# TensorE copies B to PSUM before it adds up C times h, in a selective-scan kernel

## The chip, the cores and the metric

The kernel runs on one core of one Trainium2 chip. The metric is the device time of one execution in microseconds (us). The core's engines work side by side, each through its own queue in order: TensorE (PE: matmuls; PEld: its weight loads), VectorE (DVE), ScalarE (ACT), GpSimd (POOL) and SyncE (SP: issues the DMAs). They wait for each other by semaphores.

## The reference

Two Mamba blocks (forward and backward in time) over x of 4 sequences x 2048 steps x 256 channels, a projection with residual and layer norm, then an expert layer (8 experts and a shared one, top 2) with residual and layer norm. What the change touches is the scan:

```python
def step(h, ins):
    x_t, dt_t, B_t, C_t = ins
    dA = jnp.exp(dt_t[..., None] * A)
    h = dA * h + (dt_t * x_t)[..., None] * B_t[:, None, :]
    y = jnp.einsum('bdn,bn->bd', h, C_t)
    return (h, y)
...
return ys.swapaxes(0, 1) + xc * Dp
...
y = y * jax.nn.silu(z)
return y @ out_W.T
```

with 512 inner channels and 16 states for each of them.

## The kernel before

Time is cut into chunks of 512. A **window** is one chunk in one direction: 4 sequences x 4 chunks x 2 directions = 32 windows, counted here from 0. The 512 x 16 channel-state pairs of a window are 64 **steps** of 128 pairs, and four steps make a **group**, so a window has 16 groups (0 to 15). All 32 windows are written out, and each engine has its own order through a window, by step.

For a group g the work goes round the engines:

- PE copies the group's four rows of B, spread over the partitions, into PSUM with a matmul by the identity: **B(g)**, `b_ps`, L1061. There are two buffers, so B(g) waits until DVE has read B(g - 2) (`s_u_vec`).
- ACT makes the decays (`da_vec`, `da_pool`, L589). DVE multiplies dt x by B for the first two steps of the group (`u_vec`, L854, which reads `b_ps`), POOL for the other two (`u_pool`, L713).
- DVE scans each of the four steps (`h`, L873).
- POOL multiplies the four results by C: **p(g)**, L724. It has two buffers, so p(g) waits until PE has read p(g - 2) (`s_sum`).
- PE adds the sixteen states up into PSUM with four matmuls of 32 output partitions: **fold(g)**, `y`, L1073. Ahead of every fourth group it first adds D times xc (`skip_d`, L1070), which waits until the gate before has read `y` (`s_gate`).
- After four groups DVE multiplies `y` by the gate silu(z): **gate 0 to 3**, L788, at steps 21, 37, 53 and, for the last, step 5 of the next window. It waits for fold 3, 7, 11 and 15 (`s_sum`).

On PE, **slot n** is what stands at step 4n: fold(n - 2), then B(n + 1). Between the slots PE makes the operands of the window to come (`fb`): the input products L973 (named x0 to x3 and z0 to z3), the convolution L964 (c0 to c3), the x-projection L957, dt L950 (dt0 to dt3) and copies of xc L953 (w0 to w3, for DVE's product dx0 to dx3, L780). `fb` is one PSUM bank, so each of these waits until ACT or DVE has emptied the one before. ACT passes on what comes out (X0: `xi`, L515; L0 to L3: softplus of dt, L510; Z0 to Z3: `zs`, L522). In windows 8 to 31 PE also does the projection's experts for a finished chunk: logits L1007, up L1021, the weights' transpose L1027, their copies L1035 and down L1051, with small steps on DVE (ranks, L808 to L832), POOL (L694, L698) and ACT. Where those stand among the steps is set by tables of step numbers; the change leaves the tables as they are.

Of the kernel before, what the change touches and what calls it, by code (L numbers as in the profile page):

```python
# [28 lines left out]
GROUPS = STEPS // 4  # L29
# [64 lines left out]
def build(nc, a):  # L94
    with ExitStack() as ctx:
# [834 lines left out]
        def _(pe):  # L930
# [46 lines left out]
            def project(win, t):  # L977

                pd = win.nd
                pe.wait_ge(s_staged, win.at(s_staged, t))  # L980
                if t == 0:
                    if win.after_unit:
                        pe.wait_ge(set0.m_dve, win.unit(set0.m_dve, MDVE_AT["s2"], -1))
                    pe.wait_ge(s_gate, win.at(s_gate, GATE_AT[3]))
                if pd == 0:
                    nc.tensor.matmul(mb[:, 0:DM], ones, proj_b, start=True, stop=False)
                for k in range(NT):
                    mm = nc.tensor.matmul(mb[:, 0:DM], zs[:, pd, k, t * P:(t + 1) * P], out_w[:, pd, k, :],  # L988
                                          start=(k == 0 and pd == 1), stop=(k == NT - 1))
                mm.then_inc(s_proj, 1)  # L990
# [64 lines left out]
            def b_to_psum(win, g, off):  # L1055

                if g == 0:
                    pe.wait_ge(s_b, win.at(s_b, 16, off - 1))
                pe.wait_ge(s_u_vec, win.at(s_u_vec, 2 * ((g - 2) % GROUPS) + 2, off if g >= 2 else off - 1))
                e = win.d if off == 0 else win.nd  # L1060
                nc.tensor.matmul(b_ps[g % 2][:, :], ident[:, :], b_rows[:, e, g % 4, :],  # L1061
                                 start=True, stop=True).then_inc(s_b_ps, 1)

            def add_up(win, g, off):

                i, q = divmod(g, 4)
                d = win.d if off == 0 else win.nd
                if q == 0:
                    pe.wait_ge(s_gate, win.at(s_gate, GATE_AT[(i - 1) % NT], off))
                    nc.tensor.matmul(y[:, :], skip_d[:, d, i, :], xc[:, d, i, :], start=True, stop=False)  # L1070
                pe.wait_ge(s_mul, win.at(s_mul, g + 1, off))
                for c in range(4):
                    mm = nc.tensor.matmul(y[SUB * c:SUB * (c + 1), :], fold[:, :], p[:, 4 * (g % P_GROUPS) + c, :],  # L1073
                                          start=False, stop=(q == 3))
                mm.then_inc(s_sum, 1)

            def window(win, experts):
                for s in range(STEPS):
                    if s % 4 == 0:
                        g = s // 4 - 2  # L1080
                        add_up(win, g % GROUPS, 0 if g >= 0 else -1)
                        if s // 4 + 1 < GROUPS or not win.last:
                            b_to_psum(win, (s // 4 + 1) % GROUPS, (s // 4 + 1) // GROUPS)
                    if s in PROJ_PE:
                        project(win, PROJ_PE[s])
                    for name in PE_SLOTS.get(s, ()):
                        if not win.last:
                            front(win, name)
                    if experts:
                        for name in MOE_PE.get(s, ()):  # L1090
                            expert(win, name)
# [34 lines left out]
            def rest_of_it():  # L1126
# [14 lines left out]
                tail_units(pe, one)  # L1141

            loops(pe, window, rest_of_it)


# [73 lines left out]
```

## Time and profile before

| | us |
|---|---|
| three timed runs: lowest, median, highest | 5060.77, 5064.73, 5067.78 |
| the profiled execution, its own time | 5063.52 |
| its span, first to last instruction | 5061.7 |
| PE busy | 4105.2 (81%) |
| POOL busy | 3815.0 (75%) |
| DVE busy | 3695.5 (73%) |
| ACT busy | 2463.5 (49%) |

No engine is busy all the time, and the shares are averages over 32 windows in which the engine that is waited for changes several times. The mean granted TensorE clock was 0.843 of full speed. Windows without experts take 126 to 132 us, those with experts 145 to 151 us, and four units of experts stand at the end (from about 4670 us on).

### The profile page before, as it was taken

How to read it: one execution, taken by the hardware profiler on the slowest of the kernel's cores; microseconds unless marked ns; L12 is line 12 of the kernel's file. 1: busy time of each engine (PE TensorE's matmuls, PEld its weight loads, DVE VectorE, ACT ScalarE, POOL GpSimd, SP SyncE). 2: the span in 40 equal slices, each digit the busy share in tenths (PEclk: the TensorE clock that was granted, in tenths of full speed). 3: DMA queues.
4: the chain of work that ended last, by engine and by line, in shares of the span. 5: the costliest groups of instructions: out<-in, count | busy, mean ns of one | idle time of the engine just before them, and what ended most of it. 6: DMA issues, size and time to landing. Idle time of an engine off the chain costs nothing.

```text
span 5061.7 us, 42296 instructions
## 1 busy us (share of the span) xinstructions
PE 4105.2 (81%) x12818; PEld 1763.9 (35%) x12818; DVE 3695.5 (73%) x4072; ACT 2463.5 (49%) x4057; POOL 3815.0 (75%) x1674
## 2 busy tenths in 40 slices
PE   6777777778888888888888888888888888877576
PEld 2222222223333333333333333333333333333455
DVE  2878888888778787777877778787777877878111
ACT  2555555555455455545545554554555455454121
POOL 1888888888888877788887778887777878878111
PEclk8888888888888888888888888888888888887677
DMA  3333333333333333333333333333333333331100
GB/s 130 125 121 118 118 125 124 126 131 139 115 139 123 144 133 117 145 115 137 125 141 135 114 141 123 137 121 140 139 114 133 129 125 129 138 145 51 51 17 21
DMA packets 170970, 606.48 MB, mean 120 GB/s; under 512 B 18267, under 2 KB 68453, under 8 KB 123126
## 3 DMA queue, kind: packets, MB, share of 16 engines
q1 hardware_dynamic: 170742, 603.78, 32.9%
q8 instruction: 101, 1.65, 0.1%
q14 instruction: 127, 1.04, 0.1%
HBM read 508.81 MB, written 94.90 MB: 119 GB/s over the span
## 4 chain that ended last, share of the span: by engine, by line
PE 50%; DVE 15%; issue 12%; POOL 11%; ACT 10%; DMA 1%; DVEq 0%; SPq 0%; POOLq 0%; ACTq 0%
PE fb L964 10%; PE fb L973 9%; DVE h L873 7%; POOL p L724 7%; PE y L1073 6%; PE mb L988 5%; PE b_ps L1061 5%; PE fb L950 4%; DVE u_vec L854 3%; POOL u_pool L713 3%; PE mb L1021 3%; PE mb L1051 2%; DVE dt L780 1%; ACT da_pool L589 1%; DVE small L825 1%
## 5 line engine op out<-in xcount | busy, mean ns | idle before, releaser
L724 POOL TENSOR_TENSOR p<-h,c_rows 128x2048 f32<-128x2048 f32 x512 | 2316.8, 4525 | 774.9 <-DVE h L873 453.8
L873 DVE TENSOR_TENSOR_SCAN h<-da_vec,state,u_vec 128x512 f32<-128x512 f32 x1024 | 1310.3, 1280 | 143.1 <-POOL p L724 16.7
L873 DVE TENSOR_TENSOR_SCAN h<-da_pool,state,u_pool 128x512 f32<-128x512 f32 x1024 | 1264.0, 1264 | 164.1 <-ACT da_pool L589 164.1
L713 POOL TENSOR_TENSOR u_pool<-spread,b_rows 128x1024 f32<-128x1024 f32 x512 | 1208.7, 2361 | 32.0 <-DMA spread<-dtx_d 32.0
L589 ACT ACTIVATE da_pool<-spread,a_neg 128x512 f32<-128x512 f32 x1024 | 698.0, 682 | 617.2 <-DVE h L873 616.5
L854 DVE TENSOR_TENSOR u_vec<-b_ps,spread 128x512 f32<-128x512 f32 x1024 | 706.2, 690 | 258.0 <-PE b_ps L1061 191.4
L589 ACT ACTIVATE da_vec<-spread,a_neg 128x512 f32<-128x512 f32 x1024 | 722.3, 716 | 126.5 <-DVE h L873 122.8
L1073 PE MATMUL y<-p,fold 128*32 128x512 f32 x4112 | 642.5, 702 | 141.3 <-POOL p L724 141.3
L973 PE MATMUL fb<-x_t,fw 128*128 128x512 f32 x1024 | 565.7, 680 | 141.9 <-DVE dt L780 52.3
L1061 PE MATMUL b_ps<-b_rows,ident 128*128 128x512 f32 x1024 | 654.9, 725 | 0.0
L964 PE MATMUL fb<-xi,fw 128*128 128x512 f32 x1024 | 513.3, 648 | 92.8 <-ACT xi L515 92.8
L973 PEld LDWEIGHTS fb<-x_t,fw 128*128 128x128 f32 x1024 | 201.9, 208 | 474.2 <-issue 209.8
L1061 PEld LDWEIGHTS b_ps<-b_rows,ident 128*128 128x128 f32 x1024 | 171.2, 210 | 518.0 <-issue 430.5
L950 PE MATMUL fb<-rows,thin 17*128 17x512 f32 x256 | 222.3, 961 | 150.5 <-ACT dt L510 149.8
L964 PEld LDWEIGHTS fb<-xi,fw 128*128 128x128 f32 x1024 | 207.8, 208 | 357.1 <-issue 234.0
L780 DVE TENSOR_TENSOR dt<-fb,dt 128x512 f32<-128x512 f32 x128 | 86.5, 676 | 326.8 <-PE fb L953 326.8
L1035 PE MATMUL mb<-thin,ident 9*128 9x256 f32 x448 | 191.5, 567 | 161.7 <-DVE hid L838 161.7
L1021 PE MATMUL mb<-large,wbuf 128*128 128x256 f32 x1008 | 298.9, 446 | 24.2 <-ACT hid L568 23.8
L522 ACT COPY zs<-fb 128x512 f32<-128x512 f32 x128 | 75.1, 586 | 421.0 <-PE fb L973 421.0
L1021 PEld LDWEIGHTS mb<-large,wbuf 128*128 128x128 f32 x1008 | 217.5, 222 | 147.2 <-issue 68.5
L518 ACT ACTIVATE xc<-fb,conv_b 128x512 f32<-128x512 f32 x128 | 88.1, 688 | 369.4 <-PE fb L964 369.4
L988 PE MATMUL mb<-out_w,zs 128*128 128x256 f32 x1056 | 260.4, 390 | 2.3 <-ACT stage L530 1.4
(134 smaller groups left out, 3796.6 us busy)
## 6 DMA issues: line engine op xcount, KB each, us to landing
spread<-dt_d SPq DMA_DIRECT2D x128, 1024.0 KB, 5.2
spread<-dtx_d SPq DMA_DIRECT2D x128, 1024.0 KB, 7.2
fw<-in_fw SPq DMA_DIRECT2D x33, 2048.0 KB, 8.2
wbuf<-in_w SPq DMA_DIRECT2D x49, 1152.0 KB, 6.3
b_rows<-bc SPq DMA_DIRECT2D x32, 1024.0 KB, 5.1
dt_d<-dt SPq DMA_DIRECT2D x128, 256.0 KB, 2.0
dtx_d<-dt SPq DMA_DIRECT2D x128, 256.0 KB, 2.0
c_rows<-bc SPq DMA_DIRECT2D x128, 256.0 KB, 3.6
```

What stands on the lines that cost most here:

```text
L589: nc.scalar.activation(out, dt_s[:, i % 2, s % 4, :], ACT.Exp, scale=a_neg[:, win.d, s:s + 1]).then_inc(s_exp, 1)
L713: nc.gpsimd.tensor_tensor(u_pool[:, at:at + 2, :], dtx_s[:, i % 2, 2:4, :], b_rows[:, e, q:q + 1, :].broadcast_to([P, 2, T]), ALU.mult).th ...
L724: nc.gpsimd.tensor_tensor(p[:, to:to + 4, :], h[:, at:at + 4, :], c_rows[:, q:q + 1, :].broadcast_to([P, 4, T]), ALU.mult).then_inc(s_mul, 1)
L854: nc.vector.tensor_tensor(u_vec[:, :], b_ps[s // 4 % 2][:, :], dtx_s[:, i % 2, s % 4, :], ALU.mult).then_inc(s_u_vec, 1)
L873: nc.vector.tensor_tensor_scan(h[:, s % RING, :], da, u, state[:, win.d, s:s + 1], ALU.mult, ALU.add).then_inc(s_scan, 1)
L950: mm = nc.tensor.matmul(fb[:, :], dt_w[:, nd, i * P:(i + 1) * P], rows[32:32 + RANK + 1, :], start=True, stop=True)
L964: mm = nc.tensor.matmul(fb[:, :], conv_d[:, i, k, :], xi[:, i % 2, k:k + T], start=(k == 0), stop=(k == TAPS - 1))
L973: mm = nc.tensor.matmul(fb[:, :], in_w[:, k, col:col + P], x_t[:, k, :], start=(k == 0), stop=(k == 1))
L988: mm = nc.tensor.matmul(mb[:, 0:DM], zs[:, pd, k, t * P:(t + 1) * P], out_w[:, pd, k, :], start=(k == 0 and pd == 1), stop=(k == NT - 1))
L1021: mm = nc.tensor.matmul(ex.mb[:, (e % 2) * UNIT:(e % 2 + 1) * UNIT], w1[:, k, e, :], ex.x1_t[:, k, :], start=(k == 0), stop=(k == 1))
L1061: nc.tensor.matmul(b_ps[g % 2][:, :], ident[:, :], b_rows[:, e, g % 4, :], start=True, stop=True).then_inc(s_b_ps, 1)
L1073: mm = nc.tensor.matmul(y[SUB * c:SUB * (c + 1), :], fold[:, :], p[:, 4 * (g % P_GROUPS) + c, :], start=False, stop=(q == 3))
```

## The change

In PE's loop over a window the two parts of a slot change places: B(n + 1) is now issued first, and fold(n - 2), with the `skip_d` matmul where there is one, behind it. No instruction is added or removed, no buffer, table or wait is changed, and the other engines' orders stay as they are.

```diff
             def window(win, experts):
                 for s in range(STEPS):
                     if s % 4 == 0:
+                        if s // 4 + 1 < GROUPS or not win.last:
+                            b_to_psum(win, (s // 4 + 1) % GROUPS, (s // 4 + 1) // GROUPS)
                         g = s // 4 - 2
                         add_up(win, g % GROUPS, 0 if g >= 0 else -1)
-                        if s // 4 + 1 < GROUPS or not win.last:
-                            b_to_psum(win, (s // 4 + 1) % GROUPS, (s // 4 + 1) // GROUPS)
```

PE's queue in a window with experts, slots 5 and 6, before (`large` and `wbuf` are the experts' input and weights, `xp_w` the x-projection):

```order
L1007 MATMUL mb<-router_w,large 128x8 x3
L1073 MATMUL y<-p,fold 32x512 [waits s_mul]
L1073 MATMUL y<-p,fold 32x512 x3
L1061 MATMUL b_ps<-b_rows,ident 128x512 [waits s_u_vec]
L1021 MATMUL mb<-large,wbuf 128x256 [waits s_w1,m_dve0]
L1021 MATMUL mb<-large,wbuf 128x256 x3
L957 MATMUL fb<-xc,xp_w 48x512 [waits s_act]
L957 MATMUL fb<-xc,xp_w 48x512 x3
L1070 MATMUL y<-xc,skip_d 128x512 [waits s_gate]
L1073 MATMUL y<-p,fold 32x512 [waits s_mul]
L1073 MATMUL y<-p,fold 32x512 x3
L1061 MATMUL b_ps<-b_rows,ident 128x512 [waits s_u_vec]
```

The same place now:

```order
L1007 MATMUL mb<-router_w,large 128x8 x3
L1061 MATMUL b_ps<-b_rows,ident 128x512 [waits s_u_vec]
L1073 MATMUL y<-p,fold 32x512 [waits s_mul]
L1073 MATMUL y<-p,fold 32x512 x3
L1021 MATMUL mb<-large,wbuf 128x256 [waits s_w1,m_dve0]
L1021 MATMUL mb<-large,wbuf 128x256 x3
L957 MATMUL fb<-xc,xp_w 48x512 [waits s_act]
L957 MATMUL fb<-xc,xp_w 48x512 x3
L1061 MATMUL b_ps<-b_rows,ident 128x512 [waits s_u_vec]
L1070 MATMUL y<-xc,skip_d 128x512 [waits s_gate]
L1073 MATMUL y<-p,fold 32x512 [waits s_mul]
L1073 MATMUL y<-p,fold 32x512 x3
```

B has moved ahead of the fold's wait for POOL (`s_mul`) and, in slot 6, of the wait for the gate too; the fold now ends one copy of B later, and what follows the slot stands where it stood.

PE's queue where a window without experts begins, slots 15 and 0 and the first input product, before:

```order
L1073 MATMUL y<-p,fold 32x512 [waits s_mul]
L1073 MATMUL y<-p,fold 32x512 x3
L1061 MATMUL b_ps<-b_rows,ident 128x512 [waits s_u_vec,s_b]
L1073 MATMUL y<-p,fold 32x512 [waits s_mul]
L1073 MATMUL y<-p,fold 32x512 x3
L1061 MATMUL b_ps<-b_rows,ident 128x512 [waits s_u_vec]
L973 MATMUL fb<-x_t,fw 128x512 [waits s_fw,s_xload,s_act]
```

The same place now:

```order
L1061 MATMUL b_ps<-b_rows,ident 128x512 [waits s_u_vec,s_b]
L1073 MATMUL y<-p,fold 32x512 [waits s_mul]
L1073 MATMUL y<-p,fold 32x512 x3
L1061 MATMUL b_ps<-b_rows,ident 128x512 [waits s_u_vec]
L1073 MATMUL y<-p,fold 32x512 [waits s_mul]
L1073 MATMUL y<-p,fold 32x512 x3
L973 MATMUL fb<-x_t,fw 128x512 [waits s_fw,s_xload,s_act]
```

Here x0 (L973) now stands right behind the fold, where a copy of B stood between them.

## Rows read from the trace of the kernel before

**Rows 1.** The page's chain that ended last, share of the span by engine.

```profile
PE 50%; DVE 15%; issue 12%; POOL 11%; ACT 10%; DMA 1%; DVEq 0%; SPq 0%; POOLq 0%; ACTq 0%
```

**Rows 2.** Waits over the whole span: waiting engine <- releaser: us, times, longest.

```profile
POOL p L724 <- PE y L1073: 316.8, 64, 9.3
...
DVE u_vec L854 <- PE b_ps L1061: 191.4, 85, 4.7
...
DVE zs L788 <- PE y L1073: 47.3, 44, 6.6
```

**Rows 3.** Timeline, slot 0 of window 4: start, length, engine, line, [idle before <-releaser].

```profile
620.93 0.70 DVE L854 TENSOR_TENSOR u_vec<-b_ps,spread 128x512 f32<-128x512 f32 x1
...
624.14 1.94 PE L1073 MATMUL y<-p,fold 128*32 128x512 f32 x8 [4.66 <-POOL p L724]
...
626.01 2.08 PE L1061 MATMUL b_ps<-b_rows,ident 128*128 128x512 f32 x2
...
627.53 0.72 ACT L589 ACTIVATE da_vec<-spread,a_neg 128x512 f32<-128x512 f32 x1 [0.60 <-DVE h L873]
...
630.21 0.59 ACT L515 COPY xi<-fb 128x512 f32<-128x512 f32 x1 [1.97 <-PE fb L973]
```

**Rows 4.** Timeline, slots 4 and 5 of window 10, up to DVE's scan of step 24.

```profile
1474.66 0.70 DVE L854 TENSOR_TENSOR u_vec<-b_ps,spread 128x512 f32<-128x512 f32 x1 [2.04 <-PE b_ps L1061]
...
1480.21 1.12 PE L1061 MATMUL b_ps<-b_rows,ident 128*128 128x512 f32 x2
...
1480.35 0.69 DVE L788 TENSOR_TENSOR zs<-y,zs 128x512 f32<-128x512 f32 x1 [1.46 <-PE y L1073]
...
1485.17 1.28 DVE L873 TENSOR_TENSOR_SCAN h<-da_vec,state,u_vec 128x512 f32<-128x512 f32 x1 [0.48 <-ACT da_vec L589]
```

**Rows 5.** Timeline, window 10: ACT's step ahead of softplus L0, and PE's dt1.

```profile
1493.61 0.30 ACT L537 ACTIVATE state<-h,carry 128x4 f32<-128x4 f32 x1 [0.51 <-DVE h L873]
...
1496.45 1.22 PE L950 MATMUL fb<-rows,thin 17*128 17x512 f32 x1 [3.76 <-ACT dt L510]
```

**Rows 6.** Timeline, slot 7 of window 10.

```profile
1509.47 1.13 PE L1061 MATMUL b_ps<-b_rows,ident 128*128 128x512 f32 x2
...
1509.73 4.52 POOL L724 TENSOR_TENSOR p<-h,c_rows 128x2048 f32<-128x2048 f32 x1 [9.28 <-PE y L1073]
```

**Rows 7.** Stretch p(7) to p(8): us, POOL busy, clock, DMA; then slot 9, windows 10, 13.

```profile
1509.73:1519.83 10.10, 9.95 (x5) 1.00 0.40 158
...
1519.89 0.39 PE L1027 MATMUL mb<-ident,small 128*9 128x128 f32 x2 [1.80 <-POOL small L698]
...
1521.07 1.06 PE L1073 MATMUL y<-p,fold 128*32 128x512 f32 x8
...
1523.91 0.67 DVE L788 TENSOR_TENSOR zs<-y,zs 128x512 f32<-128x512 f32 x1
...
1525.23 1.12 PE L973 MATMUL fb<-x_t,fw 128*128 128x512 f32 x2 [2.04 <-DVE dt L780]
...
1968.84 1.69 PE L1073 MATMUL y<-p,fold 128*32 128x512 f32 x8
...
1970.79 0.67 DVE L788 TENSOR_TENSOR zs<-y,zs 128x512 f32<-128x512 f32 x1
```

**Rows 8.** Timeline, window 10: DVE after slot 10, then slot 13 and gate 2.

```profile
1546.77 0.69 DVE L838 TENSOR_TENSOR hid<-hid,mb 128x512 f32<-128x512 f32 x1 [1.63 <-ACT hid L561]
...
1562.23 1.97 PE L1061 MATMUL b_ps<-b_rows,ident 128*128 128x512 f32 x2
...
1564.00 0.67 DVE L788 TENSOR_TENSOR zs<-y,zs 128x512 f32<-128x512 f32 x1
```

**Rows 9.** Stretches: us, PE PEld DVE ACT POOL busy, clock: slot 0; windows 12, 15.

```profile
624.10:628.10 4.00, 3.96 (x11) 1.27 (x12) 3.83 (x7) 2.79 (x5) 4.00 (x2) 0.50 0.24 66
1731.40:1876.70 145.30, 123.53 (x395) 53.10 (x395) 116.88 (x128) 76.22 (x126) 119.03 (x52) 0.86 0.36 132
2173.20:2324.60 151.40, 128.88 (x402) 54.78 (x402) 116.09 (x128) 76.25 (x128) 119.31 (x53) 0.85 0.36 128
```

## The prediction

> **What bounds the kernel now.** I read the chain that ended last first: PE has half of it and DVE, POOL and ACT a tenth to a seventh each [rows 1], so no engine sets the pace alone; the pace is a chain that passes from one to the next several times in a window. Then I read the list of waits for the two products that change places. DVE waited 191.4 us for a copy of B, 85 times; the fold was waited for too, 316.8 us by POOL's p and 47.3 us by DVE's gate [rows 2]. The change shortens the first kind and lengthens the other two, each time by the length of one slot half. So the question is not which sum is larger but which of these waits ends last at its place. For that I went through the timeline of two windows, 4 (without experts, from 626 us) and 10 (with experts, 1436.5 to 1583.4 us), and looked up in the others whether the same waits stand there.
>
> **What each place costs.** A copy of B takes 1.12 us at the upper clock and 2.08 us at the lower one [rows 3, 4]. Pairs of fold and B are issued back to back and nothing else is in them, so the end of a slot, and with it all that stands behind it on PE, stays where it is, unless PE had waited for POOL inside the slot. What moves is: B ends about 1.06 us earlier (more where `skip_d` was ahead of it), the fold about 1.06 us later.
>
> *Slot 0 of the windows that follow one without experts (1 to 8).* PE stood idle for 4.66 us until POOL had finished p(14), then made fold(14) at the lower clock and B(1) behind it, and only then x0, whose result ACT waited 1.97 us for [rows 3]. Now B(1) is made in the idle time: the product that frees its buffer ended at 621.63 (620.93 + 0.70), 2.5 us before the fold began, and the copy takes 2.08. So x0 moves up by 2.08 us. ACT's X0 can follow until the ACT step ahead of it ends, at 628.25, in place of 630.21: 1.9 us. From there PE goes on without a pause through c0 to c3 to ACT's softplus, so the gain is on the path. Eight windows: 8 x 1.9 = 15 us. In these windows, too, gate 0 and, at the lower clock, gate 1 come later; I take a quarter off: **-11 us** (bounds -17 and 0).
>
> *Slots 3 and 4.* DVE waits here for B: 2.04 us before u_vec of group 5 [rows 4]. It starts 1.06 us earlier, and this is most of what the change can give DVE. But five instructions on it reaches gate 0, which already waited 1.46 us for fold(3) in slot 5 [rows 4]; what is gained ahead of that wait is lost in it. Worth nothing.
>
> *Slot 5, gate 0, windows 8 to 30.* The gate began when the fold ended, at 1480.35; now it begins when the pair ends, at 1480.21 + 1.12 = 1481.33, plus the 0.07 that it took to follow: 1.05 us later. Queued behind it on DVE are the logits (for which PE's `up` waits), two scans, rank steps, and the scan of step 24, which waited 0.48 us for ACT [rows 4]. That reserve is used up: 1.05 - 0.48 = 0.57. From there DVE hands on without a wait to the scan of step 27; ACT's state copy waited for it, then come its last decay and softplus L0, for which PE's dt1 waited 3.76 us [rows 5]. After that dt1 to dt3, slot 7 and w0 follow on PE and DVE waits for w0. So the 0.57 stays: 23 windows x 0.57 = **+13 us** (bounds 0, if ACT's step moves with it, and 23 x 1.05 = 24).
>
> *Slot 7, p(7).* POOL sat idle for 9.28 us until fold(5) ended and then started p(7) [rows 6]. It starts one copy later: 1.1 us. POOL then works to p(8) without idle time (9.95 of 10.10 us), and the last small step in between is what PE's transpose L1027 waited for [rows 7], so that and w3 behind it are 1.1 us later; in slot 9, behind w3, the fold comes after B, another 1.06. Against these 2.2 us gate 1 has a reserve: it began at 1523.91, where fold(7) had ended at 1522.13, so 1.78 less 0.07 to follow = 1.71. It is late by 0.5, of which I take 0.4 since some is shared with the delay before; dx3 stands right behind it, and PE's z0 waited for dx3 [rows 7]. In windows like 13 the fold ended at 1970.53 and the gate began at 1970.79: reserve 0.19, late by 2. There are four of these (8, 13, 21, 29), nineteen like window 10. 19 x 0.4 + 4 x 1.9 = **+15 us** (bounds 0 and 23 x 2.1 = 48). p(8) itself is later but POOL waits for DVE's scan again before p(9), so the delay ends there on POOL.
>
> *Slot 10.* DVE waits for B here as well and starts earlier, p(10) starts later. Neither arrives: DVE waits two steps on for ACT's silu of the experts, 1.63 us [rows 8], which hangs on z3 behind the slot, and this does not move. Zero.
>
> *Slot 13, gate 2.* At the lower clock the pair ends at 1562.23 + 1.97 = 1564.20; the gate began at 1564.00 [rows 8]. Late by 0.27, carried on by POOL's p(13) and p(14) in the windows where p(14) is not waiting for its fold, twelve: **+3 us**. In the eleven others p(14) starts 1.06 later, but POOL afterwards waits longer than that for DVE's norm. Windows 0 and 31, with one gate wait each and no gain: **+3 us** as an estimate.
>
> Sum: -11 + 13 + 15 + 3 + 3 = +23 us on the profiled execution's 5063.5 us, which lies 1.2 us below the median of the three runs: 5086.5, and I write 5087, +0.45%.
>
> **The clock.** The stretch of slot 0 in window 4 ran at a granted clock of 0.50, the lower level (1.2 GHz), after the 4.66 us idle [rows 3, 9]. Windows of the same work took from 145.3 us (window 12) to 151.4 us (window 15), at mean granted clocks of 0.86 and 0.85 [rows 9], and the lengths repeat every eight windows; where the level falls in a window is worth up to 6 us to it, more than all terms above. Every shift of the order deals these anew, and I can't sign that: with some eight different windows behind 23, about 20 us either way on the sum. The Trainium skill ("TensorE: Matmul & The Clock Gate", section "Why this matters for your kernels") asks that idle gaps of TensorE inside a kernel be kept short so that the clock doesn't drop. By that rule B in the idle time ahead of fold(14) would hold the clock up, and slot 0's fold and x0 would run faster than I price them. No run shows it yet.
>
> **The rivals.**
>
> *The reserves are larger than I read them, waits only trade places.* The point is step 24's scan: if ACT hands over later, or PE's `up` sets the pace there, gate 0's delay ends there and gate 1 keeps its reserve. Then -11 + 0 to 10: 5053 to 5064, within 0.2%. For it: two of the six places above come out at zero already. Against: gate 0's wait stands in every window with experts, and the wait behind it is a third of the delay.
>
> *The end of the wait for p(14) wins: faster.* Slot 0 of eight windows gives all of 2.08 us, and since PE's idle time there is broken up, the fold runs at the upper clock, 1.06 us as in slot 9 [rows 7] in place of 1.94 [rows 3]: 0.9 more. 8 x 3.0 = 24 us, and the 23 windows with experts lose under 0.6 us each (14 us together); above that it is not faster by 10. 5040 to 5054, taken as 5045. The rule of the Trainium skill given above ("TensorE: Matmul & The Clock Gate") speaks for it.
>
> *POOL never catches up.* If p(7)'s 1.1 us is not made good before p(9), or gate 1 loses 2 us in most windows, 23 windows lose 1 to 2 us more: 5110 to 5135.
>
> *It does nothing*, since the two halves of a slot are the same work: only if no fold were waited for, which [rows 2] excludes; it is in the first rival's chance.
>
> **How the numbers follow.** 0.2% (10 us) is about what a measurement of this kernel can tell from none. Forecast, 5075 to 5108: 0.50. POOL's rival, above that: 0.14. Waits trade places: 0.23. Faster: 0.13. Slower is the sum of the first two, 0.64. The range goes from 5050, which leaves out the lower part of the faster rival, to 5125, which leaves out the upper end of POOL's: about 0.2 together.
>
> **What would show it.** After: PE's x0 starts right behind fold(14) in windows 1 to 8, and X0 two us earlier. The list of waits has u_vec <- b_ps well under 191 us, gate <- y over 80 us (47 + 31 x 1.06), p <- y near 350. In windows with experts the scan of step 24 has no wait for ACT, and L0 comes 0.6 us later after the window's start; gate 1 waits for the fold. Wrong would be: gate 0 no later against c3's end; window lengths with experts unchanged on average; or the mean granted clock moved by more than 0.01, which would make the sum a matter of clock.

## The result, and the profile after

The changed kernel takes 4990.7 us (median of four runs, 4984.3 to 4994.3) where the kernel before takes 5064.7: a ratio of 0.9853 (95% interval 0.9836 to 0.9870), 74 us or 1.5% faster. Slower was forecast. Its profiled execution took 4994.33 us by its own time, with a span of 4992.5 and a mean granted clock of 0.865 (before 5063.52, 5061.7 and 0.843). One execution of the first kernel with copies at dt (at the end of the experiments) took 9573.9 us where its three others took 5011 to 5020, and is left out of its median and ratio.

The chain that ended last hardly tells anything [rows 1]; POOL gave a little to ACT:

```profile
PE 50%; DVE 16%; issue 12%; ACT 12%; POOL 9%; DMA 1%; DVEq 0%; SPq 0%; POOLq 0%; ACTq 0%
```

The list of waits (waiting engine <- releaser: us, times, longest) answers to [rows 2]:

```profile
POOL p L724 <- PE y L1073: 326.4, 84, 10.3
...
DVE zs L788 <- PE y L1073: 128.1, 70, 6.6
...
DVE u_vec L854 <- PE b_ps L1061: 27.1, 31, 1.8
```

The wait for B fell by 164 us, the gates' wait for the sums rose by 81 and POOL's by 10. That is the trade that the prediction described (POOL's was forecast near 350 us); the sum of these waits says nothing of the time. Where it went shows when each window is cut at DVE's scans (one for each step; from the start of one scan to that of another, mean of windows 8 to 30, and how much of it ran at the lower clock, worked out from the profile's records of scans and of the clock):

| steps | before, us (lower clock) | after, us (lower clock) | 23 windows |
|---|---|---|---|
| 0 to 16 | 30.24 (5.0) | 29.69 (3.1) | -13 |
| 16 to 24, gate 0 | 19.62 (0) | 20.42 (0) | +18 |
| 24 to 38, dt, gate 1 | 40.14 (14.4) | 39.99 (13.8) | -3 |
| 38 to 45, z0 to z3, slot 10 | 16.06 (6.5) | 13.46 (0.3) | -60 |
| 45 to 54, gate 2 | 21.89 (15.6) | 22.25 (15.8) | +8 |
| 54 to 64, down projection | 19.90 (1.9) | 18.78 (0.4) | -26 |

Together -75 us (the rows are rounded). The windows without experts, 0 to 7, gained nothing: 1034.4 us before, 1038.8 after. So four fifths of the gain stand in seven steps, which the forecast had at nothing. PE's timeline of window 10 at this place before (start, length, line, count, [idle before <- releaser]): the transpose, slot 9's copy, then z0 and z1 (`fb<-x_t,fw`):

```profile
1519.89 0.39 PE L1027 MATMUL mb<-ident,small 128*9 128x128 f32 x2 [1.80 <-POOL small L698]
...
1522.07 1.12 PE L1061 MATMUL b_ps<-b_rows,ident 128*128 128x512 f32 x2
1525.23 2.64 PE L973 MATMUL fb<-x_t,fw 128*128 128x512 f32 x4 [2.04 <-DVE dt L780]
1528.55 3.78 PE L973 MATMUL fb<-x_t,fw 128*128 128x512 f32 x4 [0.68 <-ACT zs L522]
```

and after:

```profile
1520.21 0.39 PE L1027 MATMUL mb<-ident,small 128*9 128x128 f32 x2 [2.64 <-POOL small L698]
1520.43 1.02 PE L953 MATMUL fb<-xc,ident 128*128 128x512 f32 x2
1521.30 1.02 PE L1061 MATMUL b_ps<-b_rows,ident 128*128 128x512 f32 x2
1522.25 1.07 PE L1073 MATMUL y<-p,fold 128*32 128x512 f32 x8
1524.72 1.98 PE L973 MATMUL fb<-x_t,fw 128*128 128x512 f32 x4 [1.41 <-DVE dt L780]
1527.38 1.98 PE L973 MATMUL fb<-x_t,fw 128*128 128x512 f32 x4 [0.68 <-ACT zs L522]
```

Before, PE stood idle for 2.04 us until DVE had dx3, and z0 and z1 then took 2.64 and 3.78 us. After, the idle time is 1.41 us and each takes 1.98. The transpose (L1027) waits longer than before, 2.64 us in place of 1.80: the idle time has moved from one side of slot 9 to the other. The stretch from scan 38 to scan 45 of window 10, before and then after (us, busy times of PE, PEld, DVE, ACT, POOL, granted clock, DMA share, GB/s):

```profile
1525.09:1542.68 17.59, 16.10 (x37) 5.25 (x38) 11.43 (x12) 4.99 (x10) 12.22 (x4) 0.71 0.25 85
```

```profile
1524.59:1537.93 13.34, 11.86 (x38) 4.16 (x38) 11.21 (x12) 4.99 (x10) 12.22 (x5) 1.00 0.32 111
```

ACT and POOL are busy as long as before and DVE 0.22 us less; PE's busy time (and that of its weight loads) is what differs, 16.10 and 11.86 us, at clocks of 0.71 and 1.00 of full speed. Both stretches hold the same work but for an instruction at an edge. Summed over windows 8 to 30, z0 to z3 lost 62 us at the lower clock (1.2 GHz) in 19 windows before, and 2.7 us in two windows after.

### The profile page after: what moved, and what is told of

It is laid out like the page before. It is cut to its first block, busy times and chain, and to the rows that moved or that the text cites. A ratio compares the mean times of both kernels' runs of the same rounds, so it can differ in the third digit from the quotient of the medians.

```text
span 4992.5 us, 42296 instructions
## 1 busy us (share of the span) xinstructions
PE 3992.0 (80%) x12818; PEld 1743.1 (35%) x12818; DVE 3684.1 (74%) x4072; ACT 2460.2 (49%) x4057; POOL 3813.0 (76%) x1674
## 4 chain that ended last, share of the span: by engine, by line
PE 50%; DVE 16%; issue 12%; ACT 12%; POOL 9%; DMA 1%; DVEq 0%; SPq 0%; POOLq 0%; ACTq 0%
PE fb L964 9%; PE fb L973 9%; DVE h L873 8%; PE y L1073 6%; PE b_ps L1061 5%; PE mb L988 5%; POOL p L724 5%; PE fb L950 4%; DVE u_vec L854 4%; PE mb L1021 3%; POOL u_pool L713 2%; ACT da_pool L589 2%; PE mb L1035 1%; PE mb L1051 1%; DVE small L825 1%
## 5 line engine op out<-in xcount | busy, mean ns | idle before, releaser
L1061 PE MATMUL b_ps<-b_rows,ident 128*128 128x512 f32 x1024 | 638.7, 710 | 134.6 <-DVE u_vec L854 134.6
L1073 PE MATMUL y<-p,fold 128*32 128x512 f32 x4112 | 614.5, 673 | 14.0 <-POOL p L724 13.9
L973 PE MATMUL fb<-x_t,fw 128*128 128x512 f32 x1024 | 511.4, 622 | 142.5 <-DVE dt L780 52.7
L964 PE MATMUL fb<-xi,fw 128*128 128x512 f32 x1024 | 498.5, 632 | 95.3 <-ACT xi L515 95.3
L973 PEld LDWEIGHTS fb<-x_t,fw 128*128 128x128 f32 x1024 | 177.8, 191 | 464.8 <-issue 211.1
L1061 PEld LDWEIGHTS b_ps<-b_rows,ident 128*128 128x128 f32 x1024 | 204.0, 216 | 379.7 <-DVE u_vec L854 193.5
L964 PEld LDWEIGHTS fb<-xi,fw 128*128 128x128 f32 x1024 | 197.7, 201 | 361.2 <-issue 235.5
L1073 PEld LDWEIGHTS y<-p,fold 128*32 128x32 f32 x4112 | 84.9, 113 | 481.2 <-issue 392.6
```

The costliest lines, as they stand in the source:

```text
L964: mm = nc.tensor.matmul(fb[:, :], conv_d[:, i, k, :], xi[:, i % 2, k:k + T], start=(k == 0), stop=(k == TAPS - 1))
L973: mm = nc.tensor.matmul(fb[:, :], in_w[:, k, col:col + P], x_t[:, k, :], start=(k == 0), stop=(k == 1))
```

## The experiments

My theory after the comparison, "clock": slot 7's order makes p(7), and with it the small steps, the transpose, w3 and slot 9, later against dx3; that shortens PE's idle time ahead of z0, the clock stays at its upper level (2.4 GHz), and that is the gain. The rivals: the gain comes from DVE's wait for B in slot 10, in the same stretch of steps; or any new order would have done.

All kernels have this form of PE's loop, in which only the condition differs (here that of slot 7 alone); the order of before is `b_first = False`, the changed kernel is `b_first = True`, and four kernels also make copies of B, as said there:

```diff
                     if s % 4 == 0:
+                        b_first = s // 4 == 7
                         g = s // 4 - 2
-                        add_up(win, g % GROUPS, 0 if g >= 0 else -1)
+                        if not b_first:
+                            add_up(win, g % GROUPS, 0 if g >= 0 else -1)
                         if s // 4 + 1 < GROUPS or not win.last:
                             b_to_psum(win, (s // 4 + 1) % GROUPS, (s // 4 + 1) // GROUPS)
+                        if b_first:
+                            add_up(win, g % GROUPS, 0 if g >= 0 else -1)
```

The ratio is to the kernel before as timed beside each kernel on the same chip, where its medians were 5059.8 to 5066.4 us; so kernels are best compared by the ratio. The copy of slot 9 is B(10).

| kernel | us, median | ratio to before (95%) | windows of 23 where z0 to z3 lost time to the clock | idle ahead of z0 there / in the others |
|---|---|---|---|---|
| before | 5064.7 | | 19 | 2.03 to 2.14 / 0.50 to 0.52 |
| changed | 4990.7 | 0.9853 (0.9836 to 0.9870) | 2 | 1.75 to 1.76 / 1.41 to 1.74 |
| B(10) twice | 4999.2 | 0.9886 (0.9871 to 0.9901) | 0 | - / 1.28 and less |
| slot 7 alone | 5003.7 | 0.9892 (0.9877 to 0.9907) | 0 | - / 1.16 to 1.55 |
| slot 10 alone | 5059.4 | 1.0001 (0.9992 to 1.0011) | 17 | 2.02 to 2.14 / 0.49 to 0.74 |
| slot 14 alone | 5059.3 | 0.9999 (0.9990 to 1.0009) | 18 | 2.02 to 2.14 / 0.51 to 2.14 |
| all but slot 7 | 5084.7 | 1.0054 (1.0039 to 1.0069) | 22 | 2.21 to 2.34 / 1.41 |
| the same, B(10) twice | 4994.8 | 0.9854 (0.9838 to 0.9870) | 0 | - / 1.41 to 1.48 |
| slots 5 and 13 alone | 5084.5 | 1.0051 (1.0036 to 1.0066) | 23 | 2.02 to 2.14 / - |
| all but 5 and 13 | 4999.9 | 0.9884 (0.9870 to 0.9899) | 2 | 1.75 to 1.76 / 1.41 to 1.74 |

**More work in the idle time.** The order of before, and one copy more:

```diff
+            def b_to_psum(win, g, off, copies=1):
...
-                nc.tensor.matmul(b_ps[g % 2][:, :], ident[:, :], b_rows[:, e, g % 4, :],
-                                 start=True, stop=True).then_inc(s_b_ps, 1)
-
+                for _ in range(copies):
+                    mm = nc.tensor.matmul(b_ps[g % 2][:, :], ident[:, :], b_rows[:, e, g % 4, :],
+                                          start=True, stop=True)
+                mm.then_inc(s_b_ps, 1)
...
+                            b_to_psum(win, (s // 4 + 1) % GROUPS, (s // 4 + 1) // GROUPS,
+                                      2 if experts and s // 4 == 9 else 1)
```

> The order of before everywhere; in the windows with experts slot 9's copy B(10) is made twice, the second one over the first, so PE only gets 1.06 us more to do right ahead of z0. Theory 'clock': the changed kernel is faster because PE's idle time ahead of z0 is shorter (1.4 us in place of 2.04) and z0 to z2 then keep the upper clock, where before they lost 60 us over 19 windows at the lower one. Here the idle time falls to about 1.0 us, so z0 to z3 take 1.98 us each and the time falls by 40 to 60 us, to 5005 to 5025, by adding work. Rival 'wait for B': the gain comes from slot 10, where DVE waited 83 us for B(11); that wait stays here, so the time stays at 5065 or rises by up to 2 us (four windows have only 0.5 us of idle time to hold the second copy).

Measured: 4999.2 us, 61 us faster than before on the same chip and somewhat more than expected, with more work on PE. Its window 10 (PE's timeline; the copy is now x4):

```profile
1517.82 0.39 PE L1027 MATMUL mb<-ident,small 128*9 128x128 f32 x2 [1.82 <-POOL small L698]
...
1519.99 1.98 PE L1061 MATMUL b_ps<-b_rows,ident 128*128 128x512 f32 x4
1523.14 1.98 PE L973 MATMUL fb<-x_t,fw 128*128 128x512 f32 x4 [1.17 <-DVE dt L780]
1525.80 1.98 PE L973 MATMUL fb<-x_t,fw 128*128 128x512 f32 x4 [0.68 <-ACT zs L522]
```

Nothing else in the order moved: the transpose still waits 1.82 us and DVE gets dx3 when it did. Only the idle time ahead of z0 is filled, from 2.04 to 1.17 us. This shows the cause of the gain at z0 to z3 without the change's order. The Trainium skill ("TensorE: Matmul & The Clock Gate", section "Why this matters for your kernels") asks for no long idle gaps of TensorE inside a kernel, or the clock falls; by that rule a copy that nobody needs can pay, and here it paid 61 us. The gap that the Trainium skill names there is longer than the 2.04 us behind which the clock fell here; the measurement decides.

**Slot 7 alone** (`b_first = s // 4 == 7`):

> B first in slot 7 alone, in all windows. Theory 'clock': p(7) and with it the small steps, the transpose and w3 come 1.06 us later, slot 9 ends as much later, while dx3 moves by less, so the idle time ahead of z0 shrinks from 2.04 to about 1 us and z0 to z2 keep the upper clock: 5005 to 5030. Theory of the prediction (its term for slot 7): a delay of 0.4 to 2 us in 23 windows and nothing against it: 5070 to 5080. Rival 'wait for B' (slot 10): 5065 or a little above.

Measured: 5003.7 us, 56 us less than before. One exchange of two neighbours in one slot of sixteen gives nearly the same as the second copy; in windows 8 to 30 both are 64.6 us shorter by their profiles. The copy adds work and moves nothing, the exchange moves work and adds none; what they share is the shorter idle time ahead of z0. PE's timeline of window 10:

```profile
1516.77 0.39 PE L1027 MATMUL mb<-ident,small 128*9 128x128 f32 x2 [2.65 <-POOL small L698]
...
1518.94 1.12 PE L1061 MATMUL b_ps<-b_rows,ident 128*128 128x512 f32 x2
1521.26 1.98 PE L973 MATMUL fb<-x_t,fw 128*128 128x512 f32 x4 [1.19 <-DVE dt L780]
1523.92 1.99 PE L973 MATMUL fb<-x_t,fw 128*128 128x512 f32 x4 [0.68 <-ACT zs L522]
```

The transpose waits 0.85 us longer (2.65 against 1.80), and by as much the idle time ahead of z0 is shorter. The delay of p(7), which I had priced as a loss, costs nothing here: steps 32 to 38 take 12.24 us as before, and behind them the clock stays up.

**Slot 10 alone** (`b_first = s // 4 == 10`):

> B first in slot 10 alone, in all windows. Rival 'wait for B': u_vec of step 44 no longer waits 2.7 us in 31 windows, and 40 to 70 us go: 4995 to 5025. Theory 'clock' and the prediction's term for slot 10: DVE only waits elsewhere, for ACT's decay of step 45 behind Z3 and for the silu two steps on: 5060 to 5068.

Measured: 5059.4 us, no difference. Over the whole span DVE's wait for B fell by 61.5 us, from 191.4, and its wait for ACT's decay rose by 60.4, from 6.7:

```profile
DVE u_vec L854 <- PE b_ps L1061: 129.9, 67, 3.9
...
DVE h L873 <- ACT da_vec L589: 67.1, 41, 2.5
```

DVE's timeline of window 10 shows it at one place. The first line is u_vec of step 44, which had waited 4.69 us for B in this window before and still waits 2.63, since B(11) stands behind z0 to z3 at the lower clock:

```profile
1535.50 0.70 DVE L854 TENSOR_TENSOR u_vec<-b_ps,spread 128x512 f32<-128x512 f32 x1 [2.63 <-PE b_ps L1061]
...
1540.51 1.28 DVE L873 TENSOR_TENSOR_SCAN h<-da_vec,state,u_vec 128x512 f32<-128x512 f32 x1 [2.16 <-ACT da_vec L589]
...
1544.60 0.69 DVE L838 TENSOR_TENSOR hid<-hid,mb 128x512 f32<-128x512 f32 x1 [1.63 <-ACT hid L561]
```

The scan of step 45 now waits 2.16 us for ACT, which stands behind Z3, so the two waits together are 4.79 us where one was 4.69; the product of the experts still waits 1.63 us for the silu, as in [rows 8]. The rival falls.

**Slot 14 alone** (`b_first = s // 4 == 14`):

> B first in slot 14 alone, in all windows. In eleven windows with experts DVE waited 1.8 us for B(15) ahead of step 60, 19.8 us together, which the prediction left out. If nothing else comes late behind it: -15 to -20 us, 5045 to 5050. If p(14), which waited for the sums of the same slot in those windows, comes 1.06 us later and sets the end in its place: -5 to 0 us, 5060 to 5065.

Measured: 5059.3 us, no difference. In the eleven windows DVE no longer waits for B ahead of step 60, but in its place waits for the down projection, 131.6 us in the list of waits where it had been 114.3 in as many waits:

```profile
DVE large L842 <- PE mb L1051: 131.6, 28, 21.2
```

**All but slot 7** (`b_first = s // 4 != 7`):

> B first in every slot but slot 7. Theory 'clock through slot 7': p(7), the transpose and w3 are back at their old places, so the idle time ahead of z0 is about 2 us again, z0 to z2 fall to the lower clock in most windows with experts (60 us in sum), and the time is 5035 to 5060. Rival 'any new order that moves the phases keeps the clock up': 4985 to 5005, like the changed kernel.

Measured: 5084.7 us, 24 us slower than before and outside what I had expected, on the far side. In window 10 z0 waits 2.22 us and the clock falls:

```profile
1530.54 2.97 PE L973 MATMUL fb<-x_t,fw 128*128 128x512 f32 x4 [2.22 <-DVE dt L780]
1534.19 3.78 PE L973 MATMUL fb<-x_t,fw 128*128 128x512 f32 x4 [0.68 <-ACT zs L522]
```

So fifteen of the sixteen exchanges together make the kernel slower by 0.54%, and the rival that any new order would do falls. By the profiles 11 of the 19 us more stand in windows 0 to 7, which have no experts, and 7 in windows 8 to 30. With the second copy added to the same kernel:

> B first in every slot but slot 7 (5085 us), and in windows with experts slot 9's copy of B made twice. Theory 'clock': slot 7 matters only through the idle time ahead of z0; the second copy brings that from 2.2 to about 1.2 us, z0 to z3 keep the upper clock, 60 us go, and the time comes to that of the changed kernel: 4990 to 5030. If slot 7 had another effect of its own, the time stays above 5050.

Measured: 4994.8 us, and by the ratio (0.9854) the changed kernel's time. A copy ahead of z0 stands in for slot 7's exchange, so slot 7 acts through the idle time ahead of z0, and no other effect of it shows in the total. (By the profiles windows 8 to 30 are 7 us shorter than in the changed kernel, windows 0 to 7 6 us longer.)

**The gates by themselves** (`b_first = s // 4 in (5, 13)`), and everything but them:

> The order of before, B first in slots 5 and 13 alone: the two gates' delays by themselves. The prediction's terms: 0.57 us from step 24 on, and 0.27 us at step 54 in half the windows: +13 + 3 = +16 us, 5075. If ACT, PE and DVE take them up: 5058 to 5065. The theory 'clock' has no gain here, since nothing moves w3 and slot 9 against dx3; if it were below 5050 that theory would lack something.

> B first in every slot but 5 and 13, where the gates 0 and 2 wait for the sums. In the changed kernel, against slot 7 alone, DVE's scan of step 24 stands 0.4 us later and the one of step 54 0.36 us later. If these delays reach the end of the window, 23 x 0.76 = 17 us go away: 4970 to 4978. If they are taken up behind (as 0.4 at step 24 had become 0.2 at step 32): 4983 to 4995.

Measured: 5084.5 us, 24 us slower, where the prediction's two terms gave 16; and 4999.9, slower than the changed kernel (0.9884) and above both ranges given. The 24 us are not the two gates in windows 8 to 30, as the prediction had it: by the profiles these windows are 11 us longer, and windows 0 to 7, which the two terms leave out, 10 us. By the traces of the second kernel and the changed one gate 0 puts 0.39 us on steps 16 to 32 of a window (47.77 us without slots 5 and 13, 48.16 in the changed kernel) and gate 2 0.36 us on steps 45 to 54: 17 us in 23 windows, as hoped. (In the order of before, with slots 5 and 13 alone, steps 16 to 32 are longer by 0.15 us only.) But without these two exchanges steps 54 to 64 take 19.85 us in place of 18.78, and 25 us are lost there.

**Windows without experts alone** (`b_first = not experts`):

> B first in every slot of windows 0 to 7 alone, so also in slot 0 of windows 1 to 7. The prediction's term: x0 and all behind it 1.9 us earlier in each, -9 to -15 us: 5048. By the trace of the changed kernel: x0 is 2.1 us earlier, but POOL works without idle time from p(15) to p(3), 33 us, and what is gained up to the x-projection (1.3 us) is lost again there at the lower clock; these windows stay as long as they were: 5060 to 5067.

Measured: 5068.4 us, 1.0016 of before (1.0006 to 1.0026): no gain, and if anything a loss of 8 us. The prediction's term for slot 0 is not there.

**The end of the window.** In all kernels but the very last below steps 54 to 64 take 18.5 to 19.1 us where the lower clock is absent or lasts under 0.2 us, and 20.5 to 21.4 where 3.4 us or more of it lie in them, nothing in between. Of 23 windows 11 are of the long kind before, 2 after. From scan 54 to scan 64, window 11 before, and window 11 and, still long, window 15 after:

```profile
1713.58:1734.53 20.95, 19.95 (x76) 10.74 (x75) 17.14 (x23) 7.86 (x15) 17.94 (x12) 0.90 0.33 108
```

```profile
1704.02:1722.48 18.46, 17.53 (x74) 9.34 (x74) 17.02 (x23) 7.11 (x13) 17.58 (x12) 1.00 0.38 128
2281.97:2303.03 21.06, 20.13 (x76) 10.97 (x74) 17.02 (x23) 7.87 (x15) 17.50 (x12) 0.89 0.30 97
```

Three more runs asked which slots this needs (all but slot 5; all but slot 13; 7 and 13 alone):

> B first in every slot but slot 5, so gate 0 has its old place. If the end of the window (steps 54 to 64, 1.1 us shorter in the changed kernel) hangs on slot 13's order, it stays, and gate 0's delay of about 0.6 us in 23 windows goes: 4972 to 4982. If it hangs on slot 5 (what comes later there shifts the rest of the window against the clock's steps), it is lost: 4990 to 5003.

> B first in every slot but slot 13, so gate 2 has its old place. If the end of the window hangs on slot 13, its 1.1 us are lost in 23 windows and gate 2's 0.36 us are won: 5003 to 5012. If it hangs on slot 5: 0.36 us less, 4978 to 4985.

> The order of before, B first in slots 7 and 13 alone. If slot 13 sets the end of the window: slot 7 alone (5004) and 23 x (0.36 - 1.1) = -17 us, 4982 to 4992. If it needs others too: 5004 + 8 = 5012, 5006 to 5016.

Measured: 5006.5 us (0.9886, 0.9871 to 0.9901), 5005.9 (0.9886, 0.9869 to 0.9902) and 4993.8 (0.9859, 0.9845 to 0.9874), with 6, 9 and 4 windows of the long kind; the first lies outside both its ranges and the third between its two, so only the second came as expected. By the ratio slots 7 and 13 alone thus do as well as the whole change. With B first in slot 13 and z0 to z3 at the upper clock I counted 0 to 7 long windows (six kernels, the two below among them); with the sums first in slot 13, or with z0 to z3 at the lower clock, 6 to 17. Both seem to be wanted, but the two groups overlap, and why 6 windows remain when slot 5 is undone, I can't say.

**Can the rest of the clock be had in the same way?** In the changed kernel dt1 to dt3 and the experts' up behind them run at the lower clock in every window. I filled PE's idle time there with copies of B(8) that nobody reads, into the buffer that B(8) will fill:

```diff
+            def again(win, g, copies, cols):
+                pe.wait_ge(s_u_vec, win.at(s_u_vec, 2 * (g - 2) + 2))
+                for _ in range(copies):
+                    nc.tensor.matmul(b_ps[g % 2][:, 0:cols], ident[:, :], b_rows[:, win.d, g % 4, 0:cols],
+                                     start=True, stop=True)
...
+                            if name == "dt1":
+                                again(win, 8, 3 if experts else 1, T)
+                            elif name in ("dt2", "dt3"):
+                                again(win, 8, 1, T // 2)
```

The second kernel has two more copies at each of two places in the experts' weight copies.

> The changed kernel, with copies of B(8) that nobody reads in PE's idle time behind dt0 to dt2 (three full ones in windows with experts, one in the others, then half copies), into the buffer that B(8) will fill. In the changed kernel dt1 to dt3 and, with experts, up2 behind them run at the lower clock (13.8 us at it per window). If the copies hold the clock up, dt1 to dt3 take 1.15 in place of 2.06 us each and up2 1.9 in place of 3.8, and DVE, which waits 8.7 us for w0, goes on 2.8 to 4.7 us earlier: 4860 to 4930. If they don't, or if what is gained there is waited for again at gate 1 or by z0: 4980 to 5005.

> f1, and two copies each ahead of the second and fourth pair of the experts' weight copies, where PE waits 3.19 and 2.62 us for DVE and then runs at the lower clock to the end of the down projection. If the clock holds there: up to 1 us per window less than f1, at gate 2 and ahead of step 60, 10 to 25 us. If DVE and POOL set the pace there: as f1, within 10 us.

Measured: 5014.1 and 5025.3 us (0.9897, 0.9880 to 0.9914; 0.9914, 0.9899 to 0.9928): by the ratios 22 and 31 us slower than the changed kernel, and outside all that was expected. PE in window 10 of the first, two stretches (us, PE busy, granted clock, DMA share, GB/s), and the timeline within them (L1080 are the copies):

```profile
1482.70:1500.00 17.30, 16.14 (x49) 1.00 0.23 81
1500.00:1510.00 10.00, 10.00 (x16) 0.50 0.49 165
```

```profile
1494.12 2.84 PE L1080 MATMUL b_ps<-b_rows,ident 128*128 128x512 f32 x6
1498.01 1.12 PE L950 MATMUL fb<-rows,thin 17*128 17x512 f32 x2 [1.05 <-ACT dt L510]
...
1502.81 2.07 PE L950 MATMUL fb<-rows,thin 17*128 17x512 f32 x2
```

PE was busy 93% of the time and nowhere idle for more than 1.05 us, and at 1500.0 the clock fell all the same, and stayed down for 10 us in which PE was busy throughout. dt1 took 1.12 us in place of 2.07 in the changed kernel, dt3 2.07 in both. Steps 24 to 32 gained 0.4 us; steps 16 to 24 (0.3), 32 to 38 and 54 to 64 (0.5 each) lost more. Here the rule of the Trainium skill quoted above ("TensorE: Matmul & The Clock Gate", section "Why this matters for your kernels") does not describe what happened. In the second kernel the lower clock in steps 45 to 54 went from 15.8 to 8.9 us, and these steps took 22.75 us in place of 22.25: its mean granted clock, 0.876, is higher than the changed kernel's, and it is slower. So more time at the upper clock does not by itself make a kernel faster.

## Why the prediction was wrong

*What bounds the kernel.* Right as far as it went: waits hand over to each other, and their sum does not count. Slot 10 and slot 14 alone show it again. But I looked for what ends last among waits only. The largest single item of the stretch at steps 38 to 45, 62 us in 19 windows, was no wait but the same matmuls at 3.78 in place of 1.98 us, and it stood in the trace of before: z0, which [rows 7] shows only up to its second matmul, and z1 right behind it. The four windows with less idle time ahead of z0, which I used as those with little reserve for gate 1, showed it as well: in window 13 z0 stood 0.52 us idle and took 1.98 us.

```profile
1972.10 1.98 PE L973 MATMUL fb<-x_t,fw 128*128 128x512 f32 x4 [0.52 <-DVE dt L780]
```

*Slot 0, -11 us.* Wrong. x0 did come 2 us earlier against the scans and X0 with it (all of window 4 stands 0.86 us earlier after), and B(1) stands in the idle time as described (window 4; PE's idle time ahead of the fold is 0.42 us in place of 4.66 of [rows 3]):

```profile
620.83 2.04 PE L1061 MATMUL b_ps<-b_rows,ident 128*128 128x512 f32 x2 [2.81 <-DVE u_vec L854]
...
623.29 1.54 PE L1073 MATMUL y<-p,fold 128*32 128x512 f32 x8 [0.42 <-POOL p L724]
...
624.76 1.99 PE L973 MATMUL fb<-x_t,fw 128*128 128x512 f32 x4
```

The step that failed is "so the gain is on the path": windows 1 to 7 together took 907.2 us before and 907.9 after. POOL works without a pause through the first 33 us of window 4 (us, POOL busy, clock, DMA share, GB/s), before and after, so an earlier x0 does not move it:

```profile
626.21:659.30 33.09, 33.09 (x16) 0.96 0.31 112
625.34:658.40 33.06, 33.06 (x16) 1.00 0.35 127
```

PE's lead had shrunk to 1.3 us at the x-projection (L957), and there these eight matmuls took 1.25 us longer, at a granted clock of 0.55 in place of 0.68. Before, then after:

```profile
671.74 5.30 PE L957 MATMUL fb<-xc,xp_w 128*48 128x512 f32 x8 [2.65 <-ACT xc L496]
```

```profile
669.58 6.55 PE L957 MATMUL fb<-xc,xp_w 128*48 128x512 f32 x8 [2.85 <-ACT xc L496]
```

*Slots 3 and 4, nothing.* Not shown: steps 0 to 16 became 0.55 us shorter and steps 16 to 24, with gate 0, 0.80 longer, which fits, but no run has these two slots alone.

*Slot 5, +13 us.* Right sign, too large: 0.39 us in 23 windows is 9 us, and 0.15 us in the order of before is 3. Of the 0.80 us at steps 16 to 24 a part was given back by step 32.

*Slot 7, +15 us.* The step that failed worst. The transpose and w3 are later, as described. But gate 1 lost nothing: steps 32 to 38 take 12.25 us after and 12.24 before. The delay was mis-sized: in window 10 fold(7) ends at 1523.32 after and 1522.13 before, against a scan 38 that starts 0.50 us earlier, so 1.69 us later and not 2.2, just within the reserve of 1.71. And I did not ask what the lateness does to the idle time behind slot 9, which ends when dx3 comes; there it was worth 56 us (slot 7 alone) and 61 (the copy). The term had the wrong sign.

*Slot 10, nothing.* Right, for the reason given and one more (ACT's decay of step 45).

*Slot 13, +3 us.* Too small: the gate is late by 0.36 us in nearly all windows, 8 us.

*Slot 14* was left out of the sum: DVE waited there for B in eleven windows. By the run of slot 14 alone this was worth nothing.

*Windows 0 and 31, +3 us.* Too small: window 0 took 130.9 us in place of 127.2, and from window 31 on it was 522.8 in place of 519.5, together 7 us.

*The clock.* The prediction had it as up to 20 us either way that it could not sign, and one rival that let it help at slot 0. This is where the sum failed most: a term left without a sign and held to 20 us was larger than the whole sum, and the place was not slot 0. By the table the gain is 60 us at z0 to z3, 26 at the end of the window and 13 in steps 0 to 16 (where the lower clock went from 5.0 to 3.1 us; no run singles out a slot for it), less 18 and 8 us at the steps of gates 0 and 2. Without slot 7 the other exchanges came to +24 us, near the +23 of the sum. That is luck: slot 0 and slot 7 failed in the sum, and by the profiles over half of it stands in windows 0 to 7, where the sum had a gain. Of the signs named to look for, the mean granted clock spoke: it moved by 0.022 where 0.01 was the bound given. The windows with experts became 3.3 us shorter on average, where longer was forecast.

## What to carry to other kernels

Before summing up waits, look for the same matmul at two durations in one trace, and price what each of its places would gain at the upper clock, if others wait for it there; then ask of a change which idle times of TensorE it lengthens or shortens, whether or not they are on the path. A delay that pushes work toward a wait can be worth more than the wait it removes, and a copy that nobody reads, put into the idle time, tells in one run whether that is so. A gain at the start of a stage did not reach its end here, since the engine that is never idle there did not move.

## What the runs showed of the hardware

- In the windows with experts z0 to z3 lost time to the lower clock in 117 of the 118 windows, of six kernels, where PE had stood idle for 2.0 to 2.3 us ahead of z0, in none with 1.55 us or less, and in 9 of 23 with 1.72 to 1.76.
- The idle time just ahead does not settle it. In the windows without experts z0 kept the upper clock behind 2.14 us of idle time (window 7 before, below). PE stands idle there ahead of slot 9 as well, 1.82 us at the copy w3 where it is 1.80 us at the transpose in window 10, so the second idle time does not settle it either; what does, no run shows. And with the copies at dt1 the clock fell when PE had been busy 93% of 17.3 us.

```profile
1088.58 1.13 PE L953 MATMUL fb<-xc,ident 128*128 128x512 f32 x2 [1.82 <-DVE dt L780]
...
1093.90 1.98 PE L973 MATMUL fb<-x_t,fw 128*128 128x512 f32 x4 [2.14 <-DVE dt L780]
```

- What brings the clock down at dt1 to dt3 stays open. So does why slot 7 and the other exchanges give more together than one by one: by the profiles -66 us and +19, and -69 together, 22 us more than their sum. The end of the window accounts for about that (12 and 13 windows of the long kind by themselves, 11 before, 2 together: 23 us); the runs name slots 7 and 13 for it but no cause.
